# Folding the weight stage into its neighbours: a vision-tower block on one core

### Which function is being tuned?

```python
h = tok_ref(log_dt, Lambda, x, 1024)                       # token stage, 32 x 128 x 1024
h = concatenate([cls_tok, h], axis=1)                      # one class row per image
h = h + attn_ref(layernorm(h), Wqk_w, ..., Wo_w, Wo_b)     # 8 heads
n = layernorm(h)
q = einsum('bi,ki->bk', n.mean(1), Wq)                     # router: needs the class row too
coeffs = softmax(einsum('bk,ek->be', q, lora_keys) / sqrt(128))
hh = einsum('bsi,eir->bser', n, lora_down)
h = h + n @ W_org + einsum('be,bser,ero->bso', coeffs, hh, lora_up)
h = h + read_attn(layernorm(h), eta)                       # softmax(max - xx') x
def quant(w): s = max(max|w| per row / 127, 1e-8); return clip(round(w / s), -127, 127) * s
h = h + (gelu(quant(ln(h)) @ quant(w1).T + b1) quantised @ quant(w3).T + b3)
```

### Which lines change?

The weight block and the split block go away as blocks of their own, and so does the attention prologue's.

- Token block: DMAs for the attention and router weights are issued after the second store. Behind the last product TensorE transposes them, and VectorE does the largest weight, the scales and the class row's norm.
- Attention block: the rest of the prologue stands in front of and inside the first steps of the loop. `W_org` and the low-rank weights are loaded by DMA in steps 0 to 7. Each pair of images also quantises 64 rows of w1 and of w3 (one tile of 128x1024), which are written to DRAM. In the last steps ScalarE takes sums of magnitudes of the FFN tiles, in place of VectorE's maxima.
- Class block: w1 and w3 come back through transposing DMAs. `W_org` is transposed on TensorE here and split as it leaves PSUM; the other 8 tiles are split between the class row's steps. The class rows' base product uses the float16 pairs.
- Last block: the class rows' low-rank products and second norm are in front of the loop and in its first two steps; the DMAs of gamma, beta and the biases move behind the first loads.

```diff
 token_phase, behind the last product
+ sp.dma_start(flat, rows_in)                      # 5 weight tiles, after store(1)
+ pe.wait_ge(s["flat"], 16 * 5)
+ pe.wait_ge(s["staged"], groups)
+ for n, (_, flat, _) in enumerate(tiles):
+     transpose_tile(pe, turned[n]..., flat, ident).then_inc(s["flat_t"], 1)
...
- def weight_phase(nc, w, ident, dram): ...        # whole block
...
 attend_phase
- with ExitStack() as sub: s = Sems(nc, sub, "ac") ...   # prologue block
+ def quantum(b, turn, k):                         # VectorE
+     if k == 0:
+         dve.wait_ge(s["raw"], 32 * (turn + 1))
+         dve.tensor_reduce(wam[:], raw, X, ALU.max, apply_absolute_value=True)
+         ts(wsc[:], wam[:], 1.0 / QMAX, 1e-8, ALU.mult, ALU.max)
+         ts(scol[:, bass.ds(turn, 1)], wsc[:], 1.0, None, ALU.mult)
+         dve.reciprocal(winv[:], wsc[:])
+ def integers(b, turn, k):                        # ScalarE
+     if k == 1:
+         act.activation(raw, raw, ACT.Identity, bias=magic[:], scale=winv[:])
+         act.activation(q16, raw, ACT.Copy, bias=-MAGIC)
+ def sizes(b, turn, k):                           # ScalarE, b = 24 to 31, two tiles each
+     act.activation(junk, w["ffn"][:, 2 + t, :], ACT.Abs, accum_out=topcol[:, t:t + 1])
- pipeline(dve, [(stats_1, -3), (o_low, -2), (low_1, -4), (keep, 0), (norm_a, 3), (residual, -2), (mean_out, -4),
-                (softmax, 0), (norm_o, -1), (x_low, 2)], 8, 28)
+ pipeline(dve, [(stats_1, -3), (o_low, -2), (low_1, -4), (keep, 0), (norm_a, 3), (prepare, 3), (quantum, 0),
+                (residual, -2), (mean_out, -4), (softmax, 0), (norm_o, -1), (x_low, 2)], 8, 28)
- (high, 2)], 8, 28)
+ (high, 2), (integers, 0), (sizes, -5)], 8, 28)
...
 class block
+ for i in range(KT):
+     for m, q in (("w1", "q1"), ("w3", "q3")):
+         sp.dma_start_transpose(w[m][:, :, i * P:(i + 1) * P], dram[q][i * P:(i + 1) * P, :])
+ act.activation(w["org_tile"](kt, 0), turned[kt % 2][:], ACT.Copy, scale=scale[:, 0:1])
+ dve.scalar_tensor_tensor(w["org_tile"](kt, 1), turned[kt % 2][:], scale[:, 0:1], w["org_tile"](kt, 0), ...)
- for n in (1, 2):
-     largest(n)                                   # maxima over the FFN tiles on VectorE
- pe.matmul(y[:B, cols], xlcT[:, kt, :], w["org"][:, kt, cols], ...)           # float32
+ pe.matmul(y[:B, cols], carried["xlcTh"][:, kt, :], hi, ...)                  # float16, three passes
+ pe.matmul(y[:B, cols], carried["xlcTh"][:, kt, :], lo, ...)
+ pe.matmul(y[:B, cols], carried["xlcTl"][:, kt, :], hi, ...)
...
- def split_phase(nc, w, ident, carried, xc_dram): ...   # whole block
...
 last_phase
+ # before the loop: 32 x 3 matmuls of 128x32 with xlcTh, xlcTl (low-rank down)
- (read_c, -1), (up(1), 0), (linear2, -2)], 6, 28)
+ (read_c, -1), (up(1), 0), (class_up, 0), (linear2, -2)], 6, 28)
- pipeline(dve, [(norm2, -1), (post2, -3), (low_m, -1), (add_o, -3), ...
+ pipeline(dve, [(norm2, -1), (post2, -3), (low_m, -1), (class_out, -1), (add_o, -3), ...
```

More of the change, by code:

```diff
@@ L127, in token_phase @@
         quarter = sb("tok_quarter", [P, 1])
-        xn = sb("tok_xn", [P, B, N, 2])
-        xs = sb("tok_xs", [P, B, N, 2])
-        late = [t[:].rearrange("p b n c -> p (b n c)").rearrange("p (i j k) -> p i j k", i=2, j=GROUP) for t in (xn, xs)]
+        xn, xs = (F[:, i * B * N * 2:(i + 1) * B * N * 2].rearrange("p (b n c) -> p b n c", b=B, c=2) for i in range(2))
         lam = sb("tok_lam", [P, 2])
-        ldt = sb("tok_ldt", [P, T, 2])
-        e = {n: sb("tok_g" + n, [P, T, 2]) for n in ("k", "r", "q", "two", "dt")}
@@ L134, in token_phase @@
-        pw = sb("tok_pow", [P, T, 2], I32)
+        early = [R[:, i * 2 * T:(i + 1) * 2 * T].rearrange("p (h c) -> p h c", c=2) for i in range(7)]
+        ldt = early[0]
+        e = {n: early[1 + i] for i, n in enumerate(("k", "r", "q", "two", "dt"))}
+        pw = early[6].bitcast(I32)
         c = {n: sb("tok_c" + n, [P, 1]) for n in ("p", "half", "fl", "c", "sign", "gt", "sg", "og", "g255", "g768", "m")}
-        c2 = {n: sb("tok_d" + n, [P, 2, T]) for n in
-              ("x", "v", "k", "f", "t", "a", "em", "e1", "s", "s2", "ur", "ui")}
@@ L138, in token_phase @@
[L138 to L141, removed]
+        BLOCK = T * CHUNKS
+        b4 = {n: Q[:, i * BLOCK:(i + 1) * BLOCK].rearrange("p (h a) -> p h a", h=T)
+              for i, n in enumerate(("x", "v", "k", "f", "fc", "e", "s", "c", "er", "ei", "t"))}
+        at2, at1 = 11 * BLOCK, 11 * BLOCK + 12 * 2 * T
@@ L145, in token_phase @@
-        ph = [sb(f"tok_ph{i}", [P, GROUP, WIDTH])[:] for i in range(2)] + [late[1][:, i] for i in range(2)]
+        SIZE = GROUP * WIDTH
+        late = [grid(F, i * SIZE) for i in range(4)]
+        ee = [grid(F, (4 + i) * SIZE) for i in range(2)] + late[0:2]
+        ph = [grid(F, (6 + i) * SIZE) for i in range(2)] + late[2:4]
         kk = [sb(f"tok_kk{i}", [P, GROUP, WIDTH]) for i in range(2)]
[L147 to L150, removed]
+        g1 = [sb(f"tok_g1_{i}", [P, GROUP, CHUNKS, B]) for i in range(3)] + [product_grid(Q, 7 * D)]
@@ L154, in token_phase @@
         full = [P, GROUP, CHUNKS, B]
+        cls, xT = w["quant"][:, 2, :], w["class_xT"]
+        tiles = [(dram["wqk"].rearrange("(h c) d -> h c d", c=2)[:, 0, :], w["flat_q"], w["wq"]),
+                 (dram["wqk"].rearrange("(h c) d -> h c d", c=2)[:, 1, :], w["flat_k"], w["wk"]),
+                 (dram["wv"], w["quant"][:, 4, :], w["wv"]),
+                 (dram["wo"].rearrange("(t p) h -> p t h", p=P), w["quant"][:, 5, :], w["wo"].rearrange("p (t k) -> p t k", t=KT)),
+                 (dram["wrouter"], w["quant"][:, 6, :], w["wrouter"])]
+        rawkeys = sb("tok_keys", [EXPERTS, P])
+        top2w, wm, wvec = sb("tok_top2w", [P, 2]), sb("tok_wm", [1, 1]), sb("tok_wvec", [1, 2])
+        ones_row = sb("tok_ones", [1, P])
+        st, mv, tick = sb("tok_st", [P, 2, 6]), sb("tok_mv", [P, 2]), sb("tok_tick", [P, 1])
+        ve, rstd = sb("tok_ve", [P, 1]), sb("tok_rstd", [P, 1])
+        bank = [out[i][:].rearrange("p j k -> p (j k)") for i in range(2)]
+        turned = [bank[1][:, 0:D], bank[1][:, D:2 * D], bank[0][:, 0:D], bank[1][:, 0:D], bank[1][:, D:2 * D]]
+        tiny = bank[0][:, 3 * 512:4 * 512]
         def channel(i, j):
@@ L299, in _ @@
                 evacuate(groups - 2)
+                act.activation(w["ident16"], ident[:], ACT.Copy).then_inc(s["ident16"], 1)
                 evacuate(groups - 1)
+                for n in range(3):
+                    act.wait_ge(s["flat_t"], n + 1)
+                    act.activation(tiles[n][2], turned[n].rearrange("p (t k) -> p t k", t=KT), ACT.Copy).then_inc(s["flat_out"], 1)
             @block.vector
@@ L447, in _ @@
                     weights(i)
+                    if i + 2 == groups:
+                        product(i)
                     weights(i + 1)
-                    product(i)
+                    if i + 2 < groups:
+                        product(i)
                     product(i + 1)
@@ L837, in attend_phase @@
-        with ExitStack() as sub:
             def sb2(name, shape, dt=F32):
@@ L859, in attend_phase @@
             rstd18 = sb2("rstd18", [P, 1])
-            xl1h, xl1l = ([w["head"][:, i, :].bitcast(F16)[:, k * D:(k + 1) * D] for i in range(2)] for k in range(2))
+            xl1h, xl1l = ([room[:, 8 + i, :].bitcast(F16)[:, k * D:(k + 1) * D] for i in range(2)] for k in range(2))
             ones16 = sb2("ones16", [P, 1], F16)
@@ L989, in out_project @@
                         pe.wait_ge(s["aoTl"], b + 1)
+                        if isinstance(b, int) and b == 0:
+                            pe.wait_ge(s["wlow"], 3)
+                            pe.wait_ge(s["bo3"], 48)
                         for half in range(2):
@@ L996, in out_project @@
                         last.then_inc(s["y"], 1)
-                    pe.wait_ge(s["ones16"], 1)
+                    cT = w["class_xT"]
+                    for j, name in enumerate(("wq", "wk")):
+                        for kt in range(KT):
+                            last = pe.matmul(scores[:, j, 0:1], w[name][:, kt, :], cT[:, kt, 0:1], start=(kt == 0), stop=(kt == KT - 1))
+                    last.then_inc(s["qkc"], 1)
+                    for kt in range(KT):
+                        last = pe.matmul(prologue["vc"], cT[:, kt, :], w["wv"][:, kt, :], start=(kt == 0), stop=(kt == KT - 1))
+                    last.then_inc(s["vcp"], 1)
+                    pe.wait_ge(s["ones16"], 1)
+                    pe.wait_ge(s["square"], 1)
+                    pe.wait_ge(s["diag"], 1)
+                    pe.matmul(prologue["crow"], square, diag, start=True, stop=True).then_inc(s["crow"], 1)
+                    for c, flat in enumerate((w["flat_q"], w["flat_k"])):
+                        for kt in range(KT):
+                            last = pe.matmul(prologue["U"].rearrange("p (t c h) -> p t c h", t=KT, c=2)[:, kt, c, :],
+                                             flat[:, kt * P:(kt + 1) * P], both[:, c, :], start=True, stop=True)
```

(123 more changed lines are left out.)

894 lines of the change are left out of this document (427 added, 467 removed).

### What did one profiled run look like?

The page is one execution under the profiler, slowest core; times in us unless marked ns, Lnnn a source line. Parts: engine busy times, 40 slices in busy tenths (PEclk is TensorE's granted clock), DMA queues, the critical chain, the costliest instruction groups (busy, mean ns, idle before and its releaser), DMA issues. The chain is left out here.

```text
span 2012.3 us, 36473 instructions
## 1 busy us (share of the span) xinstructions
PE 1717.9 (85%) x13844; PEld 1139.5 (57%) x13844; DVE 1487.8 (74%) x3124; ACT 827.8 (41%) x1337; POOL 159.0 (8%) x278
## 2 busy tenths in 40 slices
PE   2678552999999995649999999999999999999853
PEld 1567442888888874225555555555555555655421
DVE  7999277578888874436778787878778787877754
ACT  6698362567767760122232322323232222323220
POOL 1000000112222210000000000000000000000000
PEclk7789756778888885869999999999999999999966
DMA  1143642567767754033242433324242433424110
GB/s 45 42 123 96 220 157 67 145 176 226 226 209 210 221 179 124 4 84 69 59 105 59 100 69 88 87 70 99 63 99 60 97 74 83 99 58 105 38 47 13
DMA packets 333643, 211.11 MB, mean 105 GB/s; under 512 B 282104, under 2 KB 303872, under 8 KB 333568
## 3 DMA queue, kind: packets, MB, share of 16 engines
q1 hardware_dynamic: 333264, 209.97, 39.7%
q10 hardware_dynamic: 304, 0.13, 0.0%
HBM read 75.50 MB, written 67.44 MB: 71 GB/s over the span
## 5 line engine op out<-in xcount | busy, mean ns | idle before, releaser
L1712 ACT ACTIVATE tw_q<-tw_yb 128x1024 bf16<-128x1024 f32 x32 | 33.8, 1057 | 430.8 <-DVE tw_yb L1499 430.8
L1593 PE MATMUL tw_h<-w_w,tw_qT 128*128 128x512 bf16 x512 | 119.8, 389 | 11.7 <-DMA tw_qT<-tw_q 6.1
L1661 PE MATMUL tw_h<-w_w,tw_q2T 128*128 128x512 bf16 x512 | 120.7, 391 | 10.4 <-DMA tw_q2T<-tw_q 10.4
L1570 PE MATMUL tw_ubank<-w_ffn 128*128 128x128 f16 x512 | 89.7, 223 | 39.4 <-DMA w_ffn<-xp_scratch 37.4
L919 PE MATMUL at_qkv<-at_xT,at_wpair 128*128 128x128 f16 x1024 | 94.1, 264 | 21.4 <-DMA at_xT<-w_ffn 21.4
L1724 POOL TENSOR_TENSOR tw_s<-tw_v,tw_mhalf 128x1 f32<-128x1 f32 x32 | 48.6, 1519 | 757.5 <-DVE tw_v L1510 757.5
L919 PEld LDWEIGHTS at_qkv<-at_xT,at_wpair 128*128 128x128 f16 x1024 | 89.0, 126 | 23.0 <-issue 20.8
L1684 ACT ACTIVATE tw_hb<-tw_hb 128x1024 f32<-128x1024 f32 x32 | 33.8, 1057 | 157.9 <-DVE tw_hb L1780 157.9
L1649 PE MATMUL tw_y<-w_ffn,tw_uTh 128*128 128x512 f16 x256 | 97.3, 380 | 0.0
L1583 PE MATMUL tw_y<-w_ffn,tw_xT 128*128 128x512 f16 x256 | 97.1, 379 | 0.0
L1582 PE MATMUL tw_y<-w_ffn,tw_xT 128*128 128x512 f16 x256 | 97.1, 379 | 0.0
(11 more groups left out here) (566 smaller groups left out, 5040.1 us busy)
## 6 DMA issues: line engine op xcount, KB each, us to landing
w_ffn<-x_scratch SPq DMA_DIRECT2D x64, 512.0 KB, 4.8
x_scratch<-tok_st SPq DMA_DIRECT2D x64, 256.0 KB, 4.3
x_scratch<-w_ffn SPq DMA_DIRECT2D x32, 512.0 KB, 2.8
xp_scratch<-w_ffn SPq DMA_DIRECT2D x32, 512.0 KB, 4.9
tw_x<-x_scratch SPq DMA_DIRECT2D x32, 512.0 KB, 4.4
out<-tw_ob SPq DMA_DIRECT2D x32, 512.0 KB, 4.9
wt_w<-in_L_ffn_w SPq DMA_DIRECT2D x16, 512.0 KB, 5.2
wt_org<-in_L_ffn_W_org SPq DMA_DIRECT2D x8, 512.0 KB, 3.6
```

Of the source, the lines that this page charges most:

```text
L1570: pe.matmul(ubank[:, j, :], hi, xT[odd][:, kt, :], start=(kt == 0), stop=False)
L1593: last = pe.matmul(h[:, cols], qT[:, kt, :], w["w1"][:, kt, cols], start=(kt == 0), stop=(kt == KT - 1))
L1661: last = pe.matmul(h[:, cols], q2T[:, kt, :], w["w3"][:, kt, cols], start=(kt == 0), stop=(kt == KT - 1))
```

### How long did it take before?

| what | us |
|---|---|
| median of 3 runs (lowest, highest) | 2013.67 (2008.14, 2017.37) |
| the profiled execution, its own time | 2014.32 |
| its span in the trace | 2012.3 |
| PE busy | 1717.9 (85%) |
| DVE busy | 1487.8 (74%) |
| ACT busy | 827.8 (41%) |

### Faster or slower?

The kernel now needs 4.2% less time.

The changed kernel took 1927.19 us (median of 4 runs, 1921.91 to 1930.57), the kernel before on the same chip 2011.93 us. The ratio is 0.9575, 95% interval 0.9541 to 0.9608: faster by about 85 us. The profiled execution took 1925.43 us with a span of 1923.7 us, 88.6 us shorter than the span before (2012.3 us).

The account below looks back on a forecast made before the run. Blocks stand one behind another with barriers, so a block's length is its price. The terms -79.7 + 6 - 25 - 33 + 12 + 3 + 8 gave -109 us, so about 1905 us, range 1878 to 1940.

Parts of the forecast that it names:

- weight block: Block ahead of the attention prologue: its whole 79.7 us was to go away.
- prologue: Attention prologue, 34.9 us: about 10 us were to stay before the first projection, 25 us saved.
- class and split block: Together 103.6 us: the merged block was to take about 70 us, 33 us saved.
- no engine is busy throughout: Weight, prologue, class and split blocks: claimed to be chains of waits whose work can overlap with something else.
- the loop's term: Attention loop: about 1.8 us more VectorE work per image pair and two ScalarE passes, estimated to cost 12 us.
- the magnitudes at its end: End of the attention loop: the magnitudes were to cost 3 us.
- The token block's end: Five attention transposes behind the token block's last product were to lengthen that block by about 6 us.
- The class rows' work in the last block: Last block's first steps: the class rows' work was to cost about 8 us.
- The way to the other side: Attention loop: 32 steps each 4 us longer from DMA traffic and VectorE, 128 us, kernel about 2018 us; slower 0.02.

### Why was the prediction right on the end and wrong on the loop?

The forecast was faster, about 1905 us, with 1878 to 1940 as the range. The time was 1927.19 us: the direction held, and the time lies in the range but 22 us above its likeliest case.

**What made the kernel faster** is what was forecast: stretches that stood by themselves between barriers left the critical path. By the two traces the weight block's 79.5 us went away whole, the prologue went from 54.2 to 23.9 us, and class and split block together from 103.6 to 60.4 us. That is 153 us. The attention loop gave back 66 us of them. One reading was wrong for the split block: the prediction said that no engine is busy throughout in it, but VectorE was busy for 22.20 of its 23.10 us. So it was VectorE's own work, not a chain of waits, that had to find room in the class block. The Trainium skill, page "Perfetto Trace Analysis", section "Optimization Strategy", says that where the most-contended engine changes over time, interleaving such regimes may improve performance; this case's traces agree, at a price of 66 us in the stage that took the work in.

**The step that failed is the size of the loop's term.** The prediction held that the added maximum and small operations, about 1.8 us on VectorE for each pair of images, fit on average and would cost 12 us over the loop by the fixed order, plus 3 us for the magnitudes at its end. It measured +66.1 us: a pair went from 24.1 to 27.1 us in the steady part (images 10 to 25, eight pairs), the first ten images from 123.6 to 145.0 us. The main cause is the quantising, by its passes and its DMAs together: 54.8 us of the 66.1. Another 7.2 us are in the tail behind image 31, and 4.1 us stayed with no quantising in the loop.

- With all of the quantising taken out of the loop the eight pairs took 191.4 us again (193.0 before, 217.1 after), and the way from image 0 to image 31 was 54.8 us shorter than in the changed kernel.
- The prediction priced the passes, and that price was about right: with the passes on one resident tile and without their DMAs, that way was 7.2 us longer than with nothing of the quantising. By the whole kernel's time (a median of 1895.14 us against 1885.04 us in one execution on another chip, both with the stores behind the loop) it is 10 us.
- It gave the added DMAs, a fetch and a store of 128x1024 for each pair, no term of their own in the sum; they stood only in its sentence on how the kernel might end slower. With the DMAs alone that way was 22.3 us longer. Hardly any of it is waiting: in the eight pairs TensorE's idle time was 3.3 us, but the same matmuls took 202.9 us in place of 190.6, with a granted clock of 0.83 in place of 0.89; busy time times clock is the same within 1% (168.4 and 169.6 us).
- The rest, some 25 us, is there only with both. The image's load is issued behind the fetch, and the fetch waits for ScalarE's last pass over the old tile, some 2.6 us in each pair. VectorE waits some 3 us for a load whose image is due three steps later, and behind that wait stand the maximum, the residual and the copy of the mean, for which TensorE waits 3.1 us in each pair. With the DMAs alone the load was late too (1.1 us for each pair), and with the passes alone VectorE was nearly as busy (172.79 us against 176.09); in either case TensorE was idle for about 0.4 us a pair. An average with slack says little when a late load and a longer chain fall on the same step.
- Moving the fetch ahead in the queue and the maximum to the other image halved TensorE's waits (24.7 to 12.3 us in eight pairs) and ended the queue's wait for ScalarE, but the kernel took 1920.98 us, only 6 us less (11 us by the ratios to the kernel before on each chip): the matmuls took 8.65 us longer at the lower clock of 0.85. So the order alone is not the cause, and a wait removed is not a gain of its size.
- The loads of `W_org` and the low-rank weights in steps 0 to 7 had no term either. Without them the first ten images took 130.7 us in place of 145.0, and the kernel 1909.46 us. Without the quantising, but with those loads, the first ten took 128.4 us: so this too is largely a price of both together, and the two savings must not be added.

**The terms that came out better.** The token block's end was to be 6 us later, for the five transposes; it was not later at all, 224.2 us in both traces, as they fitted under the last token stores. Class and split block were to save 33 us and saved 43.2: the 16 low parts, one stretch of 19.97 us before, now stand singly, 1.27 us each, between the class row's operations. The class rows' work in the last block was to cost 8 us; the block took 1138.3 us in place of 1140.0, and no run isolates why. Together these and the prologue made up 31 us of the 51 that the loop was dearer. That the time lies in the range is in part luck: without these 31 us it would have been about 1958 us.

**The way to the other side**, a loop stretched by 4 us for each of 32 steps from DMA traffic and VectorE's work, 128 us in all, named the right partners. It measured half that, 66 us over the loop.

**What stays open** is why the granted clock was lower with the DMAs alone than with the passes alone; no run isolates it. Nor was a kernel run with both passes and DMAs in which the fetch doesn't wait for ScalarE and the order stays: that the 25 us come from the late load and the longer chain in one step is read from the waits, and a part may come from passes and traffic at once, whatever waits for what. Nor were the magnitudes at the loop's end isolated, forecast at 3 us: the tail behind image 31 went from 35.0 to 42.2 us and ScalarE's busy time in it from 14.9 to 29.6 us. In the trace they stand in the chain: ScalarE does two of them, 1.04 and 1.06 us, just ahead of the last high part of an image, for which VectorE then waits 4.57 us (2.48 us before). No run took them out alone.

### What carries over to other kernels?

Work that is folded into a loop whose busiest engine has no slack has to be priced in each resource that it touches, the DMA queue's order and the traffic with them, and not only in busy time on the engine that has room. When two costs are suspected, run each alone as well as taking each away: here the passes cost 7 us alone, their DMAs 22, and both together 55. And read busy time and granted clock beside the idle time, since a wait that goes may come back as longer matmuls.

### What did the runs show of the hardware?

The granted clock fell while TensorE's records were busy without a gap. In the kernel with the fetches and stores of the quantising but without its passes, stretches at nearly full speed (2.4 GHz) and at half (1.2 GHz) follow one another, all with TensorE busy to the full. The columns are the stretch and its length, the busy us of each engine (TensorE first), then the granted clock, the DMA share and GB/s:

```profile
500.00:504.00 4.00, 4.00 (x45) 2.42 (x44) 3.03 (x8) 4.00 (x6) 0.93 (x3) 1.00 0.84 193
504.00:511.00 7.00, 7.00 (x55) 6.93 (x56) 5.74 (x17) 4.29 (x12) 0.17 (x1) 0.53 0.96 308
511.00:518.00 7.00, 7.00 (x87) 5.42 (x84) 4.47 (x11) 4.56 (x7) 2.76 (x6) 0.98 0.56 142
518.00:525.00 7.00, 7.00 (x54) 6.93 (x55) 5.51 (x17) 4.21 (x12) 0.10 (x1) 0.51 0.88 297
```

The DMA engines were busiest in the stretches at half speed (0.96 and 0.88 against 0.84 and 0.56), but these are also other parts of a step, so no cause is shown by it. TensorE was busy before each fall. What it did just before the clock fell at 504 us was sixteen matmuls of one column, of which this is the first, and then eight of 32 rows:

```profile
502.76 0.18 PE L839 MATMUL at_qkv<-at_ones,w_quant 128*128 128x1 f16 x1
...
503.25 0.71 PE L811 MATMUL at_scores<-at_kEO,at_qT 32*128 32x128 f32 x8
503.89 3.09 PE L828 MATMUL at_small<-at_vall,at_pT 128*128 x16
```

The Trainium skill, page "TensorE: Matmul & The Clock Gate", section "What's actually happening", says that the default state is throttled and that activity releases the throttle. These rows neither bear that out nor speak against it: the ends of matmuls are modelled in the profile, so a busy record is no measure of activity. The rows before the fall do not decide it by themselves either: with no quantising in the loop the same rows stand from 496.34 to 497.47 us, and the clock stayed at 1.00 until 510.

In the changed kernel a stretch at half speed and TensorE's wait share the same time:

```profile
533.00:537.00 4.00, 0.41 (x5) 0.34 (x5) 3.66 (x11) 1.91 (x2) 0.93 (x3) 0.63 0.37 139
537.00:540.00 3.00, 2.97 (x26) 2.64 (x27) 2.76 (x10) 1.47 (x7) 0.00 (x0) 0.50 0.60 208
```

Here part of the half-speed stretch costs nothing, as TensorE is idle in it. That may be one reason why taking half of the wait away gave back less than the wait; no run shows it by itself.
